# Attention of a two-image transformer core: heads paired in the row halves of TensorE, with two-part fp32r scores in place of three-part bf16 ones

## The diff under test

- q and k are split into two fp32r parts, and three products of them stand in 48 rows (96 before). Two heads share a stack: one in rows 0 to 49, the other in rows 64 to 113, each with two rows for the negated maximum. A pair of heads takes two matmuls, one in each row half of the array, into a pair of PSUM banks.
- ACT takes the exponentials of two heads in one instruction of 720 columns, and DVE reduces the maxima of two heads in one instruction. The ring has three pairs of banks where it had six single ones. P has six buffers where it had four.
- Within a step the matmuls go: scores of the first pair's first head, a maxima matmul in the same row half, then both for the second head in the other half. The second pair follows likewise. Sums (P times V) run once in every step, for the step before.
- The maxima of a whole query half are put in place by a matmul, an ACT copy into a line and four DMAs; before, each head had its own three-part split, matmuls and ACT copies into the stack. The maxima of a unit are made up to more than one unit ahead, those of unit 0 and nine of unit 1 in the convolution.
- In steps 2 to 5 and 8 to 11 of a unit PE runs one matmul of 152 columns whose output nobody reads.
- The first two expert groups have 2 and 4 tiles (4 and 3 before), the third 4 (3). The tables of positions, the loads of expert weights and the clearing of the sorted rows stand elsewhere.

```diff
-RING = 6
-NP = 4
+GP = GH // 2
+RING = 3
+NP = 3 * GP
-GROUPS = ((0, 4), (4, 3), (7, 3), (10, 3))
+GROUPS = ((0, 2), (2, 4), (6, 4), (10, 3))
-TERMS = ((0, 0), (0, 1), (1, 0), (1, 1), (0, 2), (2, 0))
+TERMS = ((0, 0), (0, 1), (1, 0))
+MAX_PARTS = 2
+TROWS = C // 2
+KROWS = SROWS + MAX_PARTS
+SUMS_BEFORE, SUMS_LEFT = (((), (1,)), ((), (1,))), 1
+FILL = ((0, 1), (1, 0))
+FILL_COLS = 152
...
-            def scores(u, s, j):
+            def scores(u, s, pp, r):
...
-                mm(half(use)[0:KB, :], stack[i][:, 1, h, kb * KB:(kb + 1) * KB],
-                   stack[i][:, 0, h, cols(qh)]).then_inc(full[slot(use)], 1)
+                rows = slice(TROWS * r, TROWS * r + KROWS)
+                last = mm(both(use)[0:KB, r, :], stack[i][rows, p, 1, kb * KB:(kb + 1) * KB],
+                          stack[i][rows, p, 0, cols(qh)], tile_position=(TROWS * r, 0))
+                if r:
+                    last.then_inc(full[slot(use)], 1)
...
+            def keep_busy(times):
+                for _ in range(times):
+                    mm(BANKS["O"][:, 0, HL:HL + FILL_COLS], K["mean_w"][:], K["o0"][:, :, 0:FILL_COLS // NG], start=False, stop=False)
...
-                    for j in range(GH):
-                        scores(u, s, j)
-                        for n in more[j:j + 1]:
-                            maxima(u + 1, n)
-                        if j == 1:
-                            chain_steps(u, s, 0)
-                    if (u, s) != (0, 0):
-                        weighted(*((u, s - 1) if s else (u - 1, STEPS - 1)))
-                    for n in more[GH:]:
-                        maxima(u + 1, n)
+                    some = next_max(u, s)
+                    for r in range(2):
+                        scores(u, s, 0, r)
+                        for v, n in some[:1]:
+                            maxima(v, n, (r,))
...
+                    keep_busy(FILL[s % 2][0] if s % NB > 1 else 0)
+                    chain_steps(u, s, 0)
+                    for r in range(2):
+                        scores(u, s, 1, r)
+                        for v, n in some[1:2]:
+                            maxima(v, n, (r,))
+                    for v, n in some[2:]:
+                        maxima(v, n)
+                    for steps in SUMS_BEFORE[s % 2][1]:
+                        if u or s >= steps:
+                            weighted(*earlier_step(u, s, steps))
+                    keep_busy(FILL[s % 2][1] if s % NB > 1 else 0)
+                    for v, qh in rows_at(u, s):
+                        max_rows(v, qh)
...
-                nc.scalar.activation(P[n % NP][:, j % 2, :], half(use)[0:KB, :], ACT.Exp, scale=SCALE).then_inc(read[slot(use)], 1)
+                nc.scalar.activation(P[n % NP], both(use)[0:KB], ACT.Exp, scale=SCALE).then_inc(read[slot(use)], 1)
...
-                nc.vector.tensor_reduce(rm[u % 2][:, n // 2, n % 2:n % 2 + 1], half(use)[0:KB, :], AX.X,
+                nc.vector.tensor_reduce(rm[u % 2][:, 2 * pp:2 * pp + 2, qb, hf:hf + 1], both(use)[0:KB], AX.X,
                                         ALU.max).then_inc(read[slot(use)], 1)
```

More of the change, by code:

```diff
@@ L106, in unit @@
+KROWS = SROWS + MAX_PARTS
+STACK_IN = 2 * 16 * len(TERMS)
+ROWS_IN = 16 * GH
+PARTS_IN = 2 * MAX_PARTS
+PIECES = ("q", "qp", "k", "kp", "v")
+FIRST_AT = {"mean.0": 52, "var.0": 58, "q.0": 69, "qp.0": 65, "k.0": 87, "kp.0": 80, "v.0": 71, "mean.1": 101, "var.1": 105,
+            "q.1": 113, "qp.1": 120, "k.1": 119, "kp.1": 116, "v.1": 133}
+CONSTS_AT = 54
+CONV_MAX = {0: (138, 164, 0, 25), 1: (180, 186, 0, 9)}
+CONV_ROWS = {(0, 0): 159, (0, 1): 179}
 def unit(u):
     return u // NG % B, u // (NG * B), u % NG
-def first_max(t):
-    lo, hi = (min(max(0, at - MAX0_AT), MAX0_TAPS) for at in (t, t + 1))
-    return range(lo * MAXIMA // MAX0_TAPS, hi * MAXIMA // MAX0_TAPS)
@@ L117 @@
[L117 to L124, removed]
-def next_max(u, s):
[L129 to L134, removed]
@@ L137, in heads_of, with spread_over @@
[L137 to L148, removed]
+def spread_over(start, end, first, count, at):
+    lo, hi = ((at + d - start) * count // (end - start) for d in range(2))
+    return range(first + lo, first + hi) if start <= at < end else range(0)
@@ new lines, in conv_max @@
+def conv_max(t):
+    return [(v, first + RING * k + r) for v, (start, end, first, count) in CONV_MAX.items()
+            for k in spread_over(start, end, 0, count // RING, t) for r in range(RING)]
+MAX_STEPS = {1: (0, 9), 2: (15, 25), 3: (24, 38), 4: (37, 49), 5: (50, 62), 6: (61, 73), 7: (75, 87)}
+ROWS_LAG = {(1, 0): 5, (1, 1): 1, (2, 0): 1, (2, 1): 2, (3, 0): 1, (3, 1): 0, (4, 0): 1, (4, 1): 3, (5, 0): 2, (5, 1): 0,
+            (6, 0): 1, (6, 1): 2, (7, 0): 2, (7, 1): 1}
+LATE_AT = (20, 24, 16, 13, 44, 18, 45, 55)
@@ new lines, in max_tile, with rows_steps @@
+def max_tile(n):
+    return n // (2 * HB) % GP, n // HALF_MAX * HB + n // 2 % HB, n % 2
+def next_max(u, s):
+    found = []
+    for v, (start, end) in MAX_STEPS.items():
+        first = sum(CONV_MAX[v][2:]) if v in CONV_MAX else 0
+        found += [(v, n) for n in spread_over(start, end, first, MAXIMA - first, u * STEPS + s)]
+    return found
+def rows_steps():
+    table = {}
+    for g in range(UNITS * STEPS):
+        for v, n in next_max(g // STEPS, g % STEPS):
+            if n % HALF_MAX == HALF_MAX - 1:
+                table.setdefault(g + ROWS_LAG[v, n // HALF_MAX], []).append((v, n // HALF_MAX))
+    return table
@@ L154, in first_chain, with rows_at @@
+ROWS_AT = rows_steps()
+def rows_at(u, s):
+    return ROWS_AT.get(u * STEPS + s, [])
 def first_chain(t):
@@ L159, in first_chain, with sums_at, earlier_step @@
             yield step, int(hf)
+EVAC_SUMS, SPREAD_SUMS, ACT_SUMS, POOL_SUMS = 2, 2, 3, 4
+def sums_at(after, u, s):
+    at = u * STEPS + s - after
+    if at >= NB - 1 and (at + 1) % NB == 0:
+        yield at // STEPS, at // NB % 2
+SUMS_BEFORE, SUMS_LEFT = (((), (1,)), ((), (1,))), 1
+FILL = ((0, 1), (1, 0))
+FILL_COLS = 152
+def earlier_step(u, s, steps):
+    return divmod(u * STEPS + s - steps, STEPS)
 def chains(u, s):
@@ L235, in tile_at, with stacks_at @@
     return None
+def stacks_at(u, s):
+    for place in range(2):
+        for step, n, i, l in beside(POOL_AT, u, s, place):
+            if step == "low" and n == 1 and (i, l) != (0, 0):
+                yield i, l
 def beside(table, u, s, place):
@@ L247 @@
 GATE_STEPS, HOT_STEP, SLOT_STEP, EXPERT_STEP = 21, 6, 15, 21
-def row_uses(u, heads):
-    return [f"rows{u}.{j}.{hf}" for j in heads for hf in range(2)]
 def step_uses(u, s):
-    ahead, more = ([f"max{u + 1}.{n}" for n in some] for some in next_max(u, s))
-    rows = row_uses(*heads_in(u, s))
-    order = ahead + (rows if s == 0 else [])
-    for j in range(GH):
-        order += [f"s{u}.{s}.{j}"] + more[j:j + 1]
-    return order + more[GH:] + (rows if s else [])
+    some = [f"max{v}.{n}" for v, n in next_max(u, s)]
+    return ([f"s{u}.{s}.0"] + some[:1] + [f"s{u}.{s}.1"] + some[1:]
+            + [f"rows{v}.{qh}" for v, qh in rows_at(u, s)])
 def slot_uses():
@@ L270, in use @@
         if at is None:
-            at, ring = f"T{ring % RING}", ring + 1
+            at, ring = f"D{ring % RING}", ring + 1
         table[name] = (at, used.get(at, 0))
@@ L276, in slot_uses @@
         for half in range(2):
-            use(f"conv{i}.{half}", "CV")
-    for t in range(2 * TAPS):
+            use(f"conv{i}.{half}", ("CV", "O")[half])
+    for t in range(2 * B * TAPS):
         for step, n in first_chain(t):
             use(f"{step}0.0.{n}")
[L281 to L286, removed]
+        for v, n in conv_max(t):
+            use(f"max{v}.{n}")
+        for (v, qh), at in CONV_ROWS.items():
+            if t == at:
+                use(f"rows{v}.{qh}")
     for u in range(UNITS):
@@ L321, in before, with pair_no, unit_pairs @@
     return USES[name][1]
-def pair_no(u, s, pair):
-    return (u * STEPS + s) * 2 + pair
+def pair_no(u, s, pp):
+    return (u * STEPS + s) * GP + pp
+def unit_pairs(g):
+    return range(GP * g, GP * (g + 1))
 LOADS = {
@@ L358, in cols @@
             return slice(hf * HL, (hf + 1) * HL)
-        ring = psum("ring", [128, RING, 512])
-        BANKS = {f"T{n}": ring[:, n:n + 1, :] for n in range(RING)}
+        ring = psum("ring", [128, 2 * RING, 512])
+        BANKS = {f"D{n}": ring[:, 2 * n:2 * n + 2, :] for n in range(RING)}
+        BANKS |= {f"T{n}": ring[:, n:n + 1, :] for n in range(2 * RING)}
         BANKS |= {"O": psum("O", [128, 1, 512]), "CV": psum("CV", [128, 1, 512])}
@@ L377, in build @@
         xc, sq = sb("xc", [C, L]), sb("sq", [C, L])
-        rm = [sb(f"rm{n}", [KB, PAIRS, 2]) for n in range(2)]
-        rmp, minus = sb("rmp", [KB, PAIRS, C - SROWS], BF16), sb("minus", [KB, KB], BF16)
+        rm = [sb(f"rm{n}", [KB, GH, NB, 2]) for n in range(2)]
+        rmp, minus = sb("rmp", [KB, NB, GH, MAX_PARTS], F32R), sb("minus", [KB, KB], F32R)
         gt, gs = sb("gt", [KB, 6, NB, E]), sb("gs", [KB, 6, NB])
```

(206 more changed lines are left out.)

193 lines of the change are left out of this document (78 added, 115 removed), and 61 rows, old and new, of tables (ACT_AT, DVE_AT, PE_AT, POOL_AT).

## The program it belongs to

```python
h = conv7x7_stride3(x, W) + b                 # 16 images, 128 channels in and out, 20x36 = 720 tokens each
h = h + attn(_layernorm(h))                   # 8 heads of 16 channels, rotary tables on q and k
h = h + ffn(_layernorm(h))                    # a second 8-head attention, then 8 experts
# in both attentions
scores = jnp.einsum('bqhd,bkhd->bhqk', q, k) * scale      # 720 x 720 for each head
attn = jnp.einsum('bhqk,bkhd->bqhd', softmax(scores), v)
# the experts
idx, gw = argmax(probs), max(probs)           # one expert of 8 for each token
out = (gelu(t @ W1[idx] + b1[idx]) @ W2[idx] + b2[idx]) * gw
```

## Baseline

| | before |
|---|---|
| time, median of 3 (lowest to highest) | 551.46 us (551.05 to 552.8) |
| profiled execution: its span on the slowest core | 551.1 us |
| PE busy | 465.6 us (84%) |
| PE weight loads busy (overlap PE) | 317.5 us (58%) |
| DVE busy | 325.4 us (59%) |
| ACT busy | 277.2 us (50%) |
| POOL busy | 139.3 us (25%) |
| chain that ended last: PE, DVE, ACT, issue, DMA | 59%, 10%, 10%, 8%, 7% |

### Profiler output for the unedited kernel

How to read it: one execution, slowest core, us unless ns; L and a number is a source line. 1 busy time by engine, 2 the same in 40 slices (tenths; PEclk the granted TensorE clock), 3 DMA queues, 4 the chain that set the end, 5 groups by cost and what they waited for, 6 DMA issues and landing times.

```text
span 551.1 us, 9530 instructions; the slowest of 8 cores (543.3 to 551.1 us)
## 1 busy us (share of the span) xinstructions
PE 465.6 (84%) x3030; PEld 317.5 (58%) x3030; DVE 325.4 (59%) x699; ACT 277.2 (50%) x677; POOL 139.3 (25%) x265
## 2 busy tenths in 40 slices
PE   0799998999998799998999988998979397781993
PEld 0799987988754344454444543443545146781883
DVE  3848046468588388686695874967853014561462
ACT  3100010201366766877777787676756384741452
POOL 3030001401226412235111343122213202444343
PEclk9999999999999999999999999999988697996897
DMA  8965109433000133300333003330000600005210
GB/s 220 290 156 170 52 1 161 134 72 67 9 2 2 24 68 69 120 1 19 71 68 122 2 1 68 72 101 2 1 1 20 144 10 6 18 28 139 48 32 24
DMA packets 22883, 36.01 MB, mean 65 GB/s; under 512 B 6092, under 2 KB 17260, under 8 KB 22738
## 3 DMA queue, kind: packets, MB, share of 16 engines
q1 hardware_dynamic: 21426, 32.31, 23.9%
q0 software_dynamic: 1408, 3.09, 1.9%
HBM read 23.45 MB, written 6.30 MB: 54 GB/s over the span
## 4 chain that ended last, share of the span: by engine, by line
PE 59%; DVE 10%; ACT 10%; issue 8%; DMA 7%; POOL 4%; DVEq 0%; SPq 0%; ACTq 0%; POOLq 0%
PE ring L559 25%; PE CV L559 24%; PE O L559 9%; ACT P L883 4%; DVE rm L1069 4%; DMA parts<-x 2%; POOL sorted_rows L1387 2%; DMA tile_rows<-sorted_rows 2%; DMA raw<-x 1%; DMA sorted_rows<-tok_rows,slots 1%; POOL rmp L1309 1%; ACT stack_second L875 1%; ACT P L912 1%; DVE x_parts L1010 1%; PE CV L725 1%
## 5 line engine op out<-in xcount | busy, mean ns | idle before, releaser
L1069 DVE TENSOR_REDUCE rm<-ring 120x1 f32<-120x360 f32 x384 | 184.1, 525 | 72.9 <-PE ring L559 69.3
L883 ACT ACTIVATE P<-ring 120x360 f32<-120x360 f32 x384 | 154.1, 477 | 60.6 <-PE ring L559 56.8
L559 PE MATMUL CV<-x_parts,wch 128*128 128x360 f32 x392 | 117.0, 366 | 19.5 <-DVE x_parts L1012 17.3
L559 PE MATMUL ring<-stack_second 96*120 96x360 bf16 (+1 forms) x384 | 99.7, 338 | 5.3 <-ACT P L883 3.9
L559 PE MATMUL ring<-big 96*120 96x360 bf16 (+1 forms) x384 | 98.2, 326 | 5.2 <-ACT P L883 2.7
L559 PEld LDWEIGHTS CV<-x_parts,wch 128*128 128x128 f32 x392 | 74.3, 195 | 23.6 <-issue 19.9
L559 PEld LDWEIGHTS ring<-stack_second 96*120 96x120 bf16 (+1 forms) x384 | 48.3, 135 | 56.1 <-issue 31.8
L559 PEld LDWEIGHTS ring<-big 96*120 96x120 bf16 (+1 forms) x384 | 48.8, 132 | 44.0 <-issue 22.3
L559 PE MATMUL CV<-x_parts,wcl 128*128 128x360 f32 x196 | 67.4, 344 | 0.0
L1309 POOL CAST rmp<-rm 120x6 bf16<-120x6 f32 x96 | 20.2, 211 | 152.7 <-DVE rm L1078 119.3
L912 ACT ACTIVATE P<-ring,b 128x120 f32<-128x120 f32 x104 | 29.0, 366 | 35.7 <-PE ring L559 25.9
(11 more groups left out here) (140 smaller groups left out, 470.7 us busy)
## 6 DMA issues: line engine op xcount, KB each, us to landing
raw<-x SPq DMA_DIRECT2D x8, 594.0 KB, 5.4
big<-parts SPq DMA_DIRECT2D x96, 45.0 KB, 2.1
stack_second<-parts SPq DMA_DIRECT2D x96, 45.0 KB, 2.1
w<-c_w SPq DMA_DIRECT2D x16, 256.0 KB, 3.7
sorted_rows<-c_empty SPq DMA_DIRECT2D x2, 1572.2 KB, 19.6
big<-w_conv SPq DMA_DIRECT2D x5, 512.0 KB, 12.5
tile_rows<-sorted_rows SPq DMA_DIRECT2D x6, 362.8 KB, 7.1
raw<-x SPq DMA_DIRECT2D x3, 540.0 KB, 3.7
```

What stands on the lines that cost most here:

```text
L559: return nc.tensor.matmul(out_ap, lhsT, rhs, start=start, stop=stop, skip_group_check=True, **kw)
L883: nc.scalar.activation(P[n % NP][:, j % 2, :], half(use)[0:KB, :], ACT.Exp, scale=SCALE).then_inc(read[slot(use)], 1)
L1069: nc.vector.tensor_reduce(rm[u % 2][:, n // 2, n % 2:n % 2 + 1], half(use)[0:KB, :], AX.X, ALU.max).then_inc(read[slot(use)], 1)
```

## Timing with the edit

The edit cost 16.1% of the run time.

The changed kernel takes 649.07 us (median of four, 635.01 to 656.87) against 551.74 us for the kernel before in the same comparison (four, 551.05 to 552.8): 1.161 times as long, 95% interval 1.150 to 1.172. Some runs of any kernel here are slow ones, in which one die's cores have a lower clock than the other's (in one of seven later runs of the kernel before, of 590.85 us, one die had 0.79 to 0.82), and ratios with an interval leave them out, so that 1.161 rests on runs of the changed kernel of 635.01 to 643.58 us. The clock in the mean of the eight cores is 0.80 to 0.83 in every run of the changed kernel. The forecast was 524 us.

A forecast was written before the change was run, and what follows sets the result against it. TensorE was taken to set the attention's pace, with ScalarE, VectorE and bank waits close behind after the change. Going from 2.73 to 2.45 us over 96 steps saves 27 us: 524 us predicted, range 500 to 550.

The forecast's parts named there:

- PE's load falls from about 2.4 to 2.0 us a step: Attention, TensorE: score and maxima matmuls shrink from 1.16 to 0.6 to 0.7 us a step; extra matmul returns some 0.2.
- The overlap that it counted on: Attention, score and maxima matmuls: two row halves overlap as the four column groups of P times V do, 0.74 us.
- The strongest way to the other side: Attention: less busy PE loses its granted clock, or the ring stalls; 2.95 us a step, 573 us; slower had chance 0.11.
- a stalling ring: Attention, PSUM banks: the ring of three pairs stalls every step; 573 us at 2.95 us a step; slower had chance 0.11.
- 2.45 us a step: Attention: expected step time after the change, against 2.73 before; 96 x 0.28 = 27 us less.
- The bank waits: Attention: three pairs of banks serve four uses a step, each held through a read of about 0.8 us; waits unpriced.
- The base of the sum: Attention before the change: about 262 us for 96 steps, 2.73 us a step, with PE's load about 2.4.
- a merged exponential: Attention, ScalarE: single exponential 0.40 us, 720-column copy 0.80; two merged take 1.45 to 1.6 us a step, 1.9 with other work.

## Review

### Why the prediction was wrong

**The main cause of the measured outcome is TensorE's granted clock, and it fell because the new score and maxima matmuls feed only 48 to 50 of the array's 128 rows.** The mean clock of the eight cores went from 0.96 to 0.82, and in the attention of the slowest core to 0.69. Three comparisons show the cause. With 48 rows in place of 96 and 128 in the old kernel, and nothing else of its schedule changed, the time went from 552.7 to 684.3 us at a clock of 0.75; with 72 rows it was 576.8 and 595.4 us in two runs, at 0.90 and 0.88. In the new kernel, matmuls of 112 rows one after the other took 585.7 us at 0.97, and as many with 48 to 50 rows, also one after the other, took 781.5 us at 0.70. The values differ too, as those with 48 rows in the old kernel, with 72 and with 112 don't subtract the maxima; but the 112-row kernel is one of them and keeps its clock.

**"PE's load falls from about 2.4 to 2.0 us a step."** It was to come from score and maxima matmuls that overlap in two row halves. This step failed. It took the time of a matmul at full clock as given, and the change halves it for long stretches: in the changed kernel the sums of a step take 1.36 us where they took 0.74, and the median P times V matmul of the second image 806 ns where it took 490. Over the attention PE was busy 270.1 us before, 2.81 a step, and 360.1 us in the changed kernel, 3.75 a step:

```profile
152.50:454.80 302.30, 270.09 (x1836) 135.18 (x1835) 195.50 (x456) 214.68 (x524) 80.75 (x184) 0.97 0.19 45
```

```profile
150.30:552.20 401.90, 360.12 (x1824) 164.39 (x1823) 180.66 (x270) 186.31 (x287) 46.72 (x66) 0.69 0.20 42
```

The overlap that it counted on is there at full clock. The timelines have four score matmuls, one after the other in the kernel before and in two halves in the changed one:

```profile
300.48 0.83 PE L559 MATMUL ring<-big 128*120 128x360 bf16 x4
```

```profile
188.40 0.59 PE L612 MATMUL ring<-big 50*120 50x360 f32 x4
```

Four take 0.83 us from first start to last end before and 0.59 after. The Trainium skill, TensorEngine Tiling (Array Packing), section Theoretical Speedup, gives up to twice the speed for contractions of 64 rows or fewer. The trace agrees: the saving of 0.24 us is about two fifths of the 0.62 us in which four follow each other in the kernel before.

**Only part of that overlap was in the order built.** The forecast halved all score and maxima work. But a step issues the first head's scores and maxima in one row half and then the second head's in the other, so that of four matmuls only the middle two are sure neighbours in different halves; 238 pairs a core start together in the attention, of 344 that can. With the order changed to scores, scores, maxima, maxima, alone, all 344 do, and the kernel took 593.6 us, 55 us less, at a clock of 0.88. It is still 41 us above the kernel before: with its full overlap the built change wins nothing either. Why the clock is higher with this order is open.

**"The strongest way to the other side: PE, less busy, loses its granted clock."** This, put together with a stalling ring, had a chance of 0.11 and a time of 573 us. The quantity was right and the condition was half of it. The falls do come after less busy stretches: on the slowest core seven of eight in the attention follow 5 us with PE busy for 2.7 to 3.7. But with 112 rows PE had such stretches too (3.23 of 5 us from 310 to 315 us) and kept 2.4 GHz. And once down, the clock of the changed kernel stayed down for up to 78.5 us with PE busy 96% of the time; with both heads in one row half it stayed at 1.2 GHz from 175 to 410 us with PE busy 97% of the time, and with 112 rows it was back after 7 us. On their slowest cores the old kernel with 48 rows fell from 2.4 GHz after 5 us with PE busy for 4.0 to 4.7, the 112-row one only after 1.9 and 1.0. A less busy PE is the occasion of a fall, and the rows fed decide whether it comes and how long it lasts; that second half, the rows, stands nowhere in the prediction. The Trainium skill, TensorE: Matmul & The Clock Gate, section Why this matters for your kernels, ties lost clock to idle gaps between bursts of matmuls. The traces agree in part: falls follow less busy stretches, but the longest idle gap of any core's PE in the changed kernel's attention was 2.6 us, and the section doesn't tie the clock to the rows fed, which made 196 us of difference between kernels with as many matmuls in the same order.

**"2.45 us a step" at full clock was too low as well.** With 112 rows and the clock back at 0.97 the attention takes 341 us (147.3 to 488.6), 3.56 us a step, against 3.14 before. The bank waits, which the sum named without a price, are what the trace shows: TensorE waits 24 us from 200 to 400 us for a pair of banks, and 6 us in the kernel before. In the stretch that both kernels run at full clock (first to last P times V matmul of the first image) the old kernel takes 221 us and the 112-row one 252. Without the 64 extra matmuls it takes 245, with PE busy for 205 us where it was busy for 204 in the old kernel: the 24 us are idle time of PE. That the ring of three pairs makes this idle time is read from the waits, and wasn't tested by a larger ring. With the overlap (order changed) the core with the highest clock, 0.96, took 228 us for the same stretch. So even near full clock nothing was won on the 221 us. Over the whole kernel the extra matmuls cost only 2 us; without them the clock was lower at the end of the attention.

**The base of the sum was off too.** Attention lasted 302 us for 96 steps before, not 262; its end was put at 425 us, where the trace has P times V matmuls until 454. So "2.73 us a step" was 3.14. And PE's load before, "about 2.4 us a step", fits no row: 48.2 of 50 us busy makes 2.63 of 2.73, and 2.81 was measured.

**What held:** a merged exponential takes 769 ns, as estimated from the 720-column copy (808), so two single ones back to back (2 x 0.40) gain next to nothing by merging. Score matmuls in two row halves do overlap. The convolution stayed as it was. The experts did too, at about 95 us after the attention.

### What to carry to other kernels

Price a matmul change in rows fed as well as in time: cutting the contraction from 96 or 128 rows to 48 costs nothing in the matmul itself (the shortest takes 313 ns with 96 or 128 rows and 312 with 48), and cost this kernel up to half of its clock. To find why a clock is low, look at what PE did before it fell, and at what it takes to come back; PE's busy share while it is low says little, as everything lasts longer then. Before packing small contractions into row halves, run the old kernel with the short contraction alone; here that one edit would have shown 684 us against 552. Where two row halves are to overlap, neighbours in the issue order must be in different halves. A ring of PSUM buffers made half as deep for wider reads may cost what the wider reads save; here that is read from waits only.

### What the runs showed of the hardware

- A busy PE may be one at half clock: 91% of the span busy at a mean clock of 0.70 (both heads in one row half) against 83% at 0.97 (112 rows), with the same 3,014 matmuls.
- Over the old kernel's schedule the mean clock of the cores was 0.96 with 96 and 128 rows, 0.90 and 0.88 with 72 (two runs) and 0.75 with 48.
- At 1.2 GHz a busy PE didn't bring the clock back when it fed few rows: 97% busy from 175 to 410 us at 0.50 with both heads in one row half. With 112 rows the longest stretch at 1.2 GHz in any core's attention was 10 us.
- The 64 extra full-array matmuls between steps did not keep the clock in the changed kernel (0.82). At 112 rows the clock at the end of the attention was higher with them (0.94 against 0.85 in the mean of the cores), and they cost 6.4 us in the stretch before, where the clock was full either way.
- All eight cores ran 221 us of attention at a granted clock of 1.00 in the kernel before, with PE busy 92% of the time.
- Cores that do the same work differ more when the clock comes and goes: 618 to 645 us in the changed kernel and 551 to 575 with 72 rows, against 543 to 551 before.
